# Expert results of a GNN with a mixture of experts: gathered by token at the end, or scattered to the output block by block

## The diff under test

Each row of `slots_x` grows from 256 to 260 elements (ROW1) and carries the token number and the router probability beside the data; rows that no token fills carry the token number N = 6250. Before the experts, X is copied once to a DRAM table `before_y` and once to the output. For every block of 128 slots GpSimd gathers the token rows of `before_y` (through the ring `XIN`), VectorE scales, cleans and adds right behind the bias, and GpSimd scatters the block to the output, with rows of number N or above dropped. `slots_y`, its stores and the closing gather by token are gone.

```diff
+BEHIND = 5
-    slots_x = nc.dram_tensor("slots_x", [DUMP + NP, D], f32).ap()
-    slots_y = nc.dram_tensor("slots_y", [DUMP, D], f32).ap()
+    slots_x = nc.dram_tensor("slots_x", [DUMP + NP, ROW1], f32).ap()
+    before_y = nc.dram_tensor("before_y", [NP, D], f32).ap()
...
# SyncE
             sp.wait_ge(s_wfree, 1)
             load_expert(0)
+            sp.dma_start(before_y.rearrange("(t p) d -> p t d", p=P),
+                         X[:, :].rearrange("p (t d) -> p t d", d=D)).then_inc(s_by, 16)
+            sp.dma_start(out[0:full * P, :].rearrange("(t p) d -> p t d", p=P),
+                         X[:, 0:full * D].rearrange("p (t d) -> p t d", d=D)).then_inc(s_out, 16)
+            sp.dma_start(out[full * P:N, :], X[0:LAST, full * D:NT * D]).then_inc(s_out, 16)
             load_expert(1)
...
                 if e >= 2:
-                    store_y(e - 2)
+                    sp.wait_ge(s_1y, RB * (e - 1))
                     load_expert(e)
...
-            store_y(E1 - 2)
-            store_y(E1 - 1)
-            for g in range(NI):
-                sp.wait_ge(s_fin, g + 1)
...                                             # stores of X to out, group by group
# GpSimd, behind the scatter to slots_x
+            po.wait_ge(s_by, 16)
+            po.wait_ge(s_out, 32)
+            for n in range(E1 * RB + BEHIND):
+                if n < E1 * RB:
+                    rows, which = tokens(n)
+                    po.wait_ge(s_idb, n // RB + 1)
+                    if n >= U:
+                        po.wait_ge(s_sum, n - U + 1)
+                    po.indirect_dma_start(out=XIN[0:rows, n % U * D:(n % U + 1) * D], out_offset=None,
+                                          in_=before_y[:, :], in_offset=which).then_inc(s_xg[n % U], 16)
+                if n >= BEHIND:
+                    m = n - BEHIND
+                    rows, which = tokens(m)
+                    col = m // RB % 2 * RB + m % RB
+                    po.wait_ge(s_sum, m + 1)
+                    po.indirect_dma_start(out=out[:, :], out_offset=which, in_=YS[0:rows, col * D:(col + 1) * D],
+                                          in_offset=None, bounds_check=N - 1, oob_is_err=False)\
+                        .then_inc(s_ys[m // RB % 2], 16)
-            for t in range(NT):
...                                             # gather of slots_y by token
# VectorE
-                normalized(slot(XIN, t % U), 0, t).then_inc(s_xin, 1)
+                normalized(RING[t % U][:, 0:D], 0, t)
+                ve.tensor_copy(RING[t % U][:, D:D + 2].rearrange("p (a c) -> p a c", a=1), IDW[:, t:t + 1, :])\
+                    .then_inc(s_xin, 1)
+            def tokens_of(e):
+                k = e % 2
+                ve.wait_ge(s_lw[k], 80 * (e // 2 + 1))
+                if e >= 2:
+                    ve.wait_ge(s_ys[k], 16 * RB * (e // 2))
+                blocks = RBF[:, k * RB * ROW1:(k + 1) * RB * ROW1].rearrange("p (r d) -> p r d", d=ROW1)
+                for into, c in ((IDB, D), (WGT, D + 1)):
...                                             # columns D and D+1 to IDB (integers) and WGT
+                last.then_inc(s_idb, 1)
             for e in range(E1):
                 k = e % 2
+                tokens_of(e)
                 for r in range(RB):
...
+                    ve.wait_ge(s_1d, n + 1)
+                    ve.tensor_tensor(y, PS[BK + r % BK][0:rows, 0:D], B2L[k][0:rows, :], ALU.add).then_inc(s_1y, 1)
+                    ve.wait_ge(s_idb, e + 1)
+                    ve.wait_ge(s_1y, n + 1)
+                    step(ve.tensor_scalar(v, y, WGT[0:rows, col:col + 1], None, ALU.mult))
+                    settle()
+                    ve.tensor_scalar(c, v, -1e4, 1e4, ALU.max, ALU.min)
+                    ve.tensor_tensor(o, v, v, ALU.is_equal)
+                    step(ve.tensor_scalar(YM[0:rows], v, 0.0, 0.0, ALU.mult, ALU.is_equal))
+                    settle()
+                    step(ve.tensor_tensor(c, c, o, ALU.mult))
+                    settle()
+                    step(ve.copy_predicated(c, YM[0:rows], v))
+                    settle()
+                    ve.wait_ge(s_xg[n % U], 16 * (n // U + 1))
+                    ve.tensor_tensor(y, XIN[0:rows, n % U * D:(n % U + 1) * D], c, ALU.add).then_inc(s_sum, 1)
-            for g in range(NI):
...                                             # the same steps on groups of 7 gathered tiles, into X
```

More of the change, by code:

```diff
@@ L142, in gnn_ffn @@
         IDS = sb("IDS", [P, NT], i32)
-        IDY = sb("IDY", [P, NT], i32)
+        IDB = sb("IDB", [P, 2 * RB], i32)
         DIE = sb("DIE", [P, 4 * Q])
@@ L163, in gnn_ffn @@
         CNT = sb("CNT", [P, NT])
+        FILL = sb("FILL", [P, ROW1])
         GBS = sb("GBS", [P, E1])
@@ L202, in gnn_ffn @@
         DEGROW = DIB[0:2, :]
-        ZB = WORK[:, 14912 - D:14912]
-        assert RS_ * Q * ROW1 + NPW <= 14912 - D
+        assert RS_ * Q * ROW1 + NPW <= 14912
         SUMS = ACC[:, :].rearrange("p (c n) -> p c n", c=KC)
@@ L231, in gnn_ffn @@
         W2L = ACC[:, 4096:4096 + 2 * FC1 * D]
-        RBF = ACC[:, 8192:8192 + 2 * RB * D]
+        RBF = ACC[:, 8192:8192 + 2 * RB * ROW1]
         B2L = [GAM, BET]
[L234 to L237, removed]
+        YV, YC, YE = ([XT[:, (3 * k + n) * D:(3 * k + n + 1) * D] for k in range(2)] for n in range(3))
+        YM = XT[:, 6 * D:7 * D].bitcast(i32)
+        WGT = MV[:, 0:2 * RB]
         NX = NT * E1
@@ L242, in gnn_ffn @@
                                                           for k in range(10))
-        SCL = NRM[:, 0:NT]
+        RING = [WORK[:, 4352 + u * ROW1:4352 + (u + 1) * ROW1] for u in range(U)]
+        IDW = NRM[:, 0:2 * NT].rearrange("p (t c) -> p t c", c=2)
         s_pad, s_const = sem("pads_set"), sem("constants_ready")
@@ L300, in gnn_ffn @@
         s_1t, s_1x, s_1u = sem("rows_transposed"), sem("rows_copied"), sem("up1_product")
[L301 to L304, removed]
+        s_1h, s_1d, s_1y = sem("hidden1_ready"), sem("down1_product"), sem("y_taken")
+        s_ys = [sem(f"blocks_scattered_{k}") for k in range(2)]
+        s_xg = [sem(f"token_rows_gathered_{u}") for u in range(U)]
+        s_idb, s_sum, s_out, s_by = sem("tokens_known"), sem("block_final"), sem("out_stored"), sem("rows_stored")
         s_vtick = sem("vector_ticks")
@@ L405, in _ @@
             sp.dma_start(tab1_v[:, :, D:ROW1], DOX[:, :].rearrange("p (t c) -> p t c", c=4)).then_inc(s_dost, 16)
-            sp.wait_ge(s_const, 12)
+            sp.wait_ge(s_const, 13)
             for k in range(CLEAR):
                 sp.dma_start(slots_x[k * 16 * P:(k + 1) * 16 * P, :].rearrange("(t p) d -> p t d", p=P),
-                             ZB.rearrange("p (a d) -> p a d", a=1).to_broadcast([P, 16, D])).then_inc(s_zf, 16)
+                             FILL[:, :].rearrange("p (a d) -> p a d", a=1).to_broadcast([P, 16, ROW1])).then_inc(s_zf, 16)
             with nc.allow_non_contiguous_dma(reason="8192 elements, once"):
@@ L446, in _ @@
             store_table(TAB4, tab4)
[L449 to L456, removed]
             def load_expert(e):
@@ L473, in _ @@
                 if e >= 2:
-                    store_y(e - 2)
+                    sp.wait_ge(s_1y, RB * (e - 1))
                     load_expert(e)
                 for r0, r1, rows in PARTS:
-                    sp.dma_start(RBF[0:rows, (k * RB + r0) * D:(k * RB + r1) * D].rearrange("p (r d) -> p r d", d=D),
+                    sp.dma_start(RBF[0:rows, (k * RB + r0) * ROW1:(k * RB + r1) * ROW1]
+                                 .rearrange("p (r d) -> p r d", d=ROW1),
                                  slots_x[e * CAP + r0 * P:e * CAP + (r1 - 1) * P + rows, :]
                                  .rearrange("(r p) d -> p r d", p=rows)).then_inc(s_lw[k], 16)
-            store_y(E1 - 2)
-            store_y(E1 - 1)
-            for g in range(NI):
-                sp.wait_ge(s_fin, g + 1)
[L486 to L490, removed]
         @block.gpsimd
@@ L496, in _ @@
                 po.memset(tile[:, :], value).then_inc(s_const, 1)
-            po.memset(ZB, 0.0).then_inc(s_const, 1)
+            po.memset(FILL[:, 0:D], 0.0).then_inc(s_const, 1)
+            po.memset(FILL[:, D:ROW1], float(N)).then_inc(s_const, 1)
             po.memset(DIB_END, 0.0).then_inc(s_const, 1)
             po.iota(IOTA[:, :], pattern=[[1, P]], base=0, channel_multiplier=0).then_inc(s_const, 1)
-            po.wait_ge(s_const, 9)
+            po.wait_ge(s_const, 10)
             po.affine_select(out=IDN[:, :], in_=IDN[:, :], compare_op=ALU.not_equal, fill=1.0, base=0,
@@ L590, in _, with tokens @@
                     out=slots_x[:, :], out_offset=bass.IndirectOffsetOnAxis(ap=IDS[:, t:t + 1].bitcast(u32), axis=0),
-                    in_=XIN[:, (t % U) * D:(t % U + 1) * D], in_offset=None).then_inc(s_sct[t % U], 16)
-            for k in range(2):
-                po.wait_ge(s_ys[k], 16 * 2 * (E1 // 2))
-            for t in range(NT):
[L597 to L602, removed]
```

(35 more changed lines are left out.)

## The computation

```python
def _L1_ffn_ref(h, gate_w, gate_b, w1, b1, w2, b2):
    T, D = 6250, 256; E, F = 8, 1024
    C = max(1, math.ceil(1.25 * T / E))                     # 977 slots per expert
    x = h.reshape(T, D)
    probs = softmax(x @ gate_w + gate_b)
    idx = argmax(probs, axis=-1)                            # one expert per token
    prb = take_along_axis(probs, idx[:, None], axis=1)[:, 0]
    one_hot = jax.nn.one_hot(idx, E)
    pos = (cumsum(one_hot, axis=0) * one_hot).sum(-1) - 1   # place within the expert
    kept = pos < C
    buf = zeros((E, C, D)).at[idx, where(kept, pos, C)].set(x, mode='drop')
    hmid = relu(einsum('ecd,edf->ecf', buf, w1) + b1[:, None, :])
    ybuf = einsum('ecf,efd->ecd', hmid, w2) + b2[:, None, :]
    y = ybuf[idx, minimum(pos, C - 1)] * (prb * kept)[:, None]
    return nan_to_num(y, nan=0.0, posinf=1e4, neginf=-1e4)
...
    x = x + _L1_ffn_ref(_layernorm(x)[None], ...)[0]        # the output
```

## Where the time went without the edit

| what | before |
|---|---|
| median of 3 runs (lowest, highest), us | 6191.15 (6186.2, 6193.6) |
| profiled execution, us | 6191.06 |
| its span, us | 6189.4 |
| mean granted TensorE clock, share of full speed | 0.621 |
| busy, share of the span: TensorE matmul / VectorE / ScalarE / GpSimd | 74% / 27% / 17% / 54% |
| moved by DMA, whole span | 542.15 MB, mean 88 GB/s |

### Profiler output for the unedited kernel

How to read it: one execution, slowest core, us unless ns; L and a number is a source line. 1 busy time by engine, 2 the same in 40 slices (tenths; PEclk the granted TensorE clock), 3 DMA queues, 4 the chain that set the end, 5 groups by cost and what they waited for, 6 DMA issues and landing times. The chain is left out here.

```text
span 6189.4 us, 60356 instructions
## 1 busy us (share of the span) xinstructions
PE 4584.6 (74%) x21274; PEld 4043.3 (65%) x21275; DVE 1648.5 (27%) x4857; ACT 1080.5 (17%) x3416; POOL 3334.0 (54%) x3455
## 2 busy tenths in 40 slices
PE   6778777777677777789977777777677777767992
PEld 5657666667666666666646666666666666655661
DVE  6863333334111111143451111112111111150005
ACT  6802222223222222112230000001000000011220
POOL 0027777775777777500027777773677777711004
PEclk9995555556555555579965555556555555568996
DMA  2133333333333333200023333332333333311212
GB/s 65 42 85 101 105 105 105 105 105 106 104 105 105 106 105 105 80 21 0 0 68 105 105 105 105 105 105 76 101 105 105 105 105 105 100 51 60 82 62 90
DMA packets 273063, 542.15 MB, mean 88 GB/s; under 512 B 84019, under 2 KB 160465, under 8 KB 272785
## 3 DMA queue, kind: packets, MB, share of 16 engines
q0 software_dynamic: 164448, 450.98, 25.4%
q1 hardware_dynamic: 102070, 81.20, 4.3%
q10 hardware_dynamic: 6268, 6.40, 0.3%
HBM read 483.30 MB, written 55.04 MB: 87 GB/s over the span
## 5 line engine op out<-in xcount | busy, mean ns | idle before, releaser
L517 POOL DMA_INDIRECT WORK<-tab,SRC x3328 | 3179.1, 955 | 1875.6 <-issue 1012.3
L688 PE MATMUL PSA<-XIN,WORK 128*128 128x64 f32 x11648 | 2668.1, 424 | 1023.1 <-DMA WORK<-tab,SRC 756.0
L688 PEld LDWEIGHTS PSA<-XIN,WORK 128*128 128x128 f32 x11648 | 2538.5, 330 | 1153.1 <-DMA WORK<-tab,SRC 832.3
L1312 DVE TENSOR_TENSOR ACC<-ACC,PSA 128x128 f32 x832 | 238.4, 287 | 2750.8 <-PE PSA L688 2750.8
L955 ACT ACTIVATE XIN<-XIN,NRM 128x64 f32<-128x64 f32 x1456 | 386.7, 336 | 776.5 <-DVE XIN L1295 709.1
L688 PE MATMUL PSA<-XT,WORK 128*128 128x64 f32 x1664 | 381.5, 424 | 128.8 <-DMA WORK<-tab,SRC 104.9
L688 PEld LDWEIGHTS PSA<-XT,WORK 128*128 128x128 f32 x1664 | 362.9, 330 | 147.1 <-DMA WORK<-tab,SRC 119.6
L599 POOL DMA_INDIRECT XIN<-slots_y,IDY x49 | 75.5, 1541 | 495.6 <-DMA slots_y<-WORK 478.0
L1295 DVE TENSOR_TENSOR XIN<-IOTA,DST 128x256 f32<-128x256 int16 x728 | 300.4, 414 | 75.6 <-issue 39.8
L638 PE MATMUL PSA<-ACC 128*49 128x128 f32 x1664 | 202.1, 275 | 49.5 <-ACT ACC L922 46.6
L879 PE MATMUL PSA<-ACC,WORK 128*128 128x256 f32 (+1 forms) x1024 | 223.2, 380 | 6.1 <-ACT WORK L1093 6.1
(11 more groups left out here) (240 smaller groups left out, 2911.2 us busy)
## 6 DMA issues: line engine op xcount, KB each, us to landing
WORK<-tab,SRC POOLq DMA_INDIRECT x3328, 2.7
tab<-WORK SPq DMA_DIRECT2D x196, 128.0 KB, 1.8
ACC<-in_L_ffn_w SPq DMA_DIRECT2D x16, 1024.0 KB
slots_x<-WORK SPq DMA_DIRECT2D x4, 2048.0 KB
ACC<-slots_x SPq DMA_DIRECT2D x8, 896.0 KB
slots_y<-WORK SPq DMA_DIRECT2D x8, 896.0 KB
X<-in_x ACTq DMA_DIRECT2D x1, 6144.0 KB
out_x<-X SPq DMA_DIRECT2D x6, 896.0 KB
```

The lines of the kernel that those rows point to most:

```text
L517: po.indirect_dma_start(out=ROWS[c % (RS_ * Q)][:, 0:width], out_offset=None, in_=tab[:, :], in_offset=bass.IndirectOffsetOnAxis(ap=SRC[:, ...
L688: last = pe.matmul(PS[KC * h + c][:, 0:W], rows[:, c * P:(c + 1) * P], chosen[:, j * W:(j + 1) * W], start=(j == 0), stop=(j == Q - 1))
L1312: return ve.tensor_tensor(both, both, two[:, :, 0:W], ALU.add)
```

## On the chip

Change in run time: -1.8%.

| what | before | after |
|---|---|---|
| median of 8 runs each (lowest, highest), us | 6188.98 (6186.2, 6193.6) | 6075.88 (6071.45, 6078.54) |
| profiled execution, us | 6191.06 | 6078.3 |
| its span, us | 6189.4 | 6076.6 |
| mean granted TensorE clock | 0.621 | 0.624 |
| busy, share of the span: TensorE matmul / VectorE / ScalarE / GpSimd | 74% / 27% / 17% / 54% | 75% / 28% / 18% / 56% |

The ratio is 0.9817, with a 95% interval of 0.9806 to 0.9827: 113 us less.

The account below looks back on a forecast made before the run. TensorE was taken to bound the experts, with the last bias add at 6070.3 us; 6070.3 + 3.2 (last block) + 6.9 (scatter's issue and landing) = 6080.4 us. The forecast was 6082 us, range 6072 to 6096.

Parts of the forecast that it names:

- TensorE bounds the experts, and VectorE has the time to take the finishing in: In the experts: TensorE's two products bound the chain up to 6069.85 us; VectorE waits 217 us in one half of blocks.
- The tail that stays: Behind the last bias add: one block's seven further steps with waits, 3.2 us, then the scatter's issue and landing, 6.9 us.
- A block costs VectorE 3.6 us against TensorE's 3.49, so it lags by about 1 us: In the second product: VectorE, slower per block than TensorE, lags some 1 us, made up during the next first product.
- The two copies of X, 12.8 MB, hide between the router and the scatter: Ahead of the experts: 40 us at 318 GB/s while DMA engines idle during router and slots, done before the scatter.
- The copy of number and weight per tile costs 1 us at the start: In the scatter to the slots: the copy hides behind GpSimd's 0.97 us per scatter, but for about 1 us at the start.
- The strongest way to slower: In the blocks, through ring and two YS buffers: over 9.1 us instead of 7.2; at 10 us, about 6260; slower 0.03.

## Looking back

### Why the prediction was right

The prediction said 6082 us, between 6072 and 6096; measured were 6075.88 us (ratio 0.9817, 0.9806 to 0.9827). **The main cause of the 113 us: the tail behind the last product, in which TensorE did nothing, shrank from 119.1 to 8.6 us, because the finishing of each block (scaling, cleaning, adding the token's row, scattering) now runs while TensorE computes the next ones.** That it is the overlap and not the new form was shown by putting the same block steps back behind the last expert: 6245.66 us, 0.9% above the kernel before.

Point by point:

- *TensorE bounds the experts, and VectorE has the time to take the finishing in.* Right. 159 us of VectorE and 130 us of GpSimd moved into the experts, and apart from the first expert's first product (28.32 to 26.48 us) every product took as long as before. With no finishing at all the kernel took 6070.82 us; by the traces that saves 8.3 us, the last block alone.
- *The tail that stays: 3.2 us of VectorE and 6.9 us of issue and landing.* Right in kind, and 1.5 us too large: 2.70 and 5.9 us. The 3.2 held 2.8 us of steps and 0.4 us of waits between them. The steps took 2.61 us in all, since the two with constants took 0.29 and 0.28 us and not 0.36, and the waits came to 0.09 us, since some steps start before the one ahead has ended. The 6.9 came from a plain store of 106 rows at the end of the old kernel.
- *A block costs VectorE 3.6 us against TensorE's 3.49, so it lags by about 1 us.* This step was wrong. From bias add to last add a block takes 3.15 us, and VectorE waits 0.30 us for TensorE at each, so there is no lag. Such a lag would have shown at the last expert alone, where no next product makes it up (the 6082 us had no term for it): with one gather in flight at a time a block took 4.0 us or more (4.1 in the last expert), and the kernel 6084.72 us, 9 us more and not the 42 us that 64 blocks' excess of 0.65 us comes to.
- *The two copies of X, 12.8 MB, hide between the router and the scatter.* Right. They moved at 337 to 385 GB/s in stretches of 10 us (the first with loads of weights among them), above the 318 taken, and the DMA engines were idle again some 19 us ahead of the scatter. Their place carries this: put directly ahead of the first load of rows, they made TensorE wait 39 us longer for these rows, and the kernel took 6122.43 us.
- *The copy of number and weight per tile costs 1 us at the start.* Not seen: from the last step of the slot numbers to the first scatter it was 1.56 us before and 1.65 after.
- *The strongest way to slower: gather, cleaning and scatter wait for one another, over 9 us a block.* It did not come about: with up to seven gathers in flight the blocks followed one another at 3.45 us, TensorE's pace, and even with one gather at a time at 4.0 to 5.3 us, but for the eighth of an expert. What blocks that all take over 7.2 us cost stays untested.

In the trace the miss is 4.8 us (6080.4 and 1 us at the start against a span of 6076.6), in three parts: the 1.5 us of the tail, the 1 us at the start, and 2.3 us that the prediction had no term for, a first expert that started 0.46 us sooner and whose first product took 1.84 us less. The cause of these 2.3 us stays open. That product took 28.31 us in the kernel without the finishing, 26.58 us in the one with the finishing put back to the end, and 26.48 us in the one with one gather in flight; with one trace of each kernel, what comes from the kernel and what from the execution cannot be told apart. Behind 80 us in which TensorE had idled at 0.50 (1.2 GHz), the mean granted clock from 5605 to 5615 us was 0.61 before and 0.83 after, and 1.00 (2.4 GHz) from 5615 us on in both.

### What to carry to other kernels

A closing stage that reads all results of a bounding engine can be worth taking apart even if the pieces do more work in all: here 64 blocks cost 175 us at the end in place of 119, and 8.6 us, the last block alone, when each followed its own product. To see whether it fits, compare a block's time with the bounding engine's whole period per block (here 7.2 us) for the steady state, and with its pace in the last phase (3.45 us) for what shows at the end. The second was seen: blocks of 4.0 to 5.3 us (the eighth of an expert up to 9.8) cost 9 us in all, at the last expert. The first is argued: no run had every block above 7.2 us. Data that the pieces need is best put in place before the bounding stage starts, in a stretch where the queue is idle: the same 12.8 MB cost nothing that the trace shows in one place and 47 us in another.

### What the runs showed of the hardware

In this layer the issue of an indirect transfer of up to 128 rows took GpSimd 0.94 to 1.26 us when VectorE was idle or on operations of up to 256 columns, and up to 2.63 us beside operations of 1792 columns in the old tail. The timeline of the kernel before, GpSimd and VectorE:

```profile
6084.69 0.95 POOL L599 DMA_INDIRECT XIN<-slots_y,IDY  x1 [0.30 <-issue]
...
6090.77 2.02 DVE L1819 TENSOR_TENSOR WORK<-WORK 128x1792 f32<-128x1792 f32 x1
6091.16 2.45 POOL L599 DMA_INDIRECT XIN<-slots_y,IDY  x1 [0.30 <-issue]
6092.83 2.14 DVE L1821 COPY_PREDICATED WORK<-WORK 128x1792 f32<-128x1792 int32 x1
...
6103.57 2.63 POOL L599 DMA_INDIRECT XIN<-slots_y,IDY  x1 [0.30 <-issue]
```

The Trainium skill, "GPSIMD Engine Reference", section "Specifications", says that GpSimd's SBUF interfaces are shared with VectorE, with contention beside VectorE instructions that run in a 2-port mode or have two SBUF inputs; this trace agrees as far as it goes (2.45 us beside the 1792 wide operations, 0.95 us without), but no run separates the inputs of an operation from its width. In the blocks of 256 the same issue took 1.02 to 1.04 us on average, so it lost little beside the small operations.

The stores of X from SBUF ran at 385 GB/s between 5476 and 5486 us of the changed kernel. The Trainium skill, "DMA: Bandwidth & Descriptors", section "Specifications", gives a limit of about 358 GB/s per core for HBM, half of what the two cores of a stack have; the measurement stands above that here, where the program runs on one core.

A scatter whose rows are partly dropped cost as much as a full one: at least 7816 - 6250 = 1566 of the slots hold no token, yet the 64 issues to the output took 1.02 us on average, none under 0.98 us, and landed after a median of 2.5 us, against 0.98 and 2.5 us for the scatter to the slots.

A load waited for the stores ahead of it on its queue: with the two copies of X put directly ahead of the load of the rows, SyncE came to issue that load only at 5634.81 us, 33 us after the copies began, and TensorE got the rows 11.9 us later, against 5.5 us in the changed kernel.

A gather that started beside a load of weights landed late: with one gather in flight, the eighth gather of the first expert was issued at 5665.12 us, 0.5 us after that load, and VectorE's add could start 8.5 us later. In the last expert, where no weights are loaded, it was 3.3 us (6065.10 to 6068.35 us).
